# Weight tiles times q and k in a graph-attention kernel: high and low parts of q and k as one moving operand

### What does this kernel compute?

```python
def rgat_conv(x, W, q, k, b, src, dst, etype, heads, out_ch, n_nodes):
    xr = jnp.einsum('nd,rdf->rnf', x, W)        # W: 3 relations, 768 x 768
    oi = xr[etype, dst]
    oj = xr[etype, src]
    qi = oi @ q                                 # q, k: 768 x 4 (layer 1), 768 x 1 (layer 2)
    kj = oj @ k
    alpha = jax.nn.leaky_relu(qi + kj, NEG_SLOPE)
    ...
```

### What was edited?

The high and low parts of q and k are written side by side into one tile, so that wt_hi meets both in one matmul of 16 (or 4) columns, and wt_lo meets the high part alone, added onto the first half of the columns. The two halves then stand in PSUM separately. ScalarE reads the second half out (wqk_s), VectorE adds the first (wqk_f), ScalarE rounds that to wqk_hi and VectorE forms wqk_lo.

```diff
-        qk_hi = place("qk_hi", [P, K6, 2, H], F16, 158016)
-        qk_lo = place("qk_lo", [P, K6, 2, H], F16, 158144)
+        qk = place("qk", [P, K6, 2, 2 * H], F16, 158016)
...
+        wqk_s = place("wqk_s", [P, K6, 2 * R * H], F32, 132096)
+        wqk_f = place("wqk_f", [P, K6, 2 * R * H], F32, 132832)
...
@@ ScalarE, rounds of the normalising stage
                 if i == 2:
                     act.wait_ge(wt_used, WT_TILES)
-                    act.activation(wqk_hi[:, :, :], ps[:, 4, 0:K6 * 2 * R * H].rearrange("p (k n) -> p k n", k=K6), ACT.Copy, scale=SPLIT ** -2).then_inc(wqk_step, 1)
...
+                    act.activation(wqk_s[:, :, :], ps[:, 4, 0:K6 * 4 * R * H].rearrange("p (k s n) -> p k s n", k=K6, s=2)[:, :, 1, :], ACT.Copy, scale=SPLIT ** -2).then_inc(wqk_step, 1)
...
+                if i == 3:
+                    act.wait_ge(wqk_step, 4)
+                    act.activation(wqk_hi[:, :, :], wqk_f[:, :, :], ACT.Copy).then_inc(wqk_step, 1)
...
@@ VectorE, the same rounds
+                if i == 2:
+                    dve.wait_ge(wqk_step, 2)
+                    dve.scalar_tensor_tensor(wqk_f[:, :, :], ps[:, 4, 0:K6 * 4 * R * H].rearrange("p (k s n) -> p k s n", k=K6, s=2)[:, :, 0, :], SPLIT ** -2,
+                                             wqk_s[:, :, :], ALU.mult, ALU.add).then_inc(wqk_step, 1)
...
                 if i == 3:
-                    dve.wait_ge(wqk_step, 2)
-                    dve.scalar_tensor_tensor(wqk_lo[:, :, :], ps[:, 4, 0:K6 * 2 * R * H].rearrange("p (k n) -> p k n", k=K6), SPLIT ** -2, wqk_hi[:, :, :],
-                                             ALU.mult, ALU.subtract).then_inc(wqk_step, 1)
...
+                    dve.wait_ge(wqk_step, 6)
+                    dve.tensor_tensor(wqk_lo[:, :, :], wqk_f[:, :, :], wqk_hi[:, :, :], ALU.subtract).then_inc(wqk_step, 1)
...
@@ TensorE, wq_tile
-                        q_hi, q_lo = qk_hi[:, nb, :, :], qk_lo[:, nb, :, :]
+                        q = qk[:, nb, :, :]
...
-                    pe.matmul(o, hi[:, cols], q_hi, start=(t % (WT_TILES // 2) == 0 and k == 0), stop=False, skip_group_check=True)
-                    pe.matmul(o, hi[:, cols], q_lo, start=False, stop=False, skip_group_check=True)
-                    last = pe.matmul(o, lo[:, cols], q_hi, start=False, stop=(nb == K6 - 1), skip_group_check=True)
+                    pe.matmul(o, hi[:, cols], q.rearrange("p s x -> p (s x)"), start=(t % (WT_TILES // 2) == 0 and k == 0), stop=False, skip_group_check=True)
+                    last = pe.matmul(o[:, 0:2], lo[:, cols], q[:, 0, :], start=False, stop=(nb == K6 - 1), skip_group_check=True)
```

More of the change, by code:

```diff
@@ L171, in build @@
         wt_lo = [place(f"wt_lo{j}", [P, D], F16, 80384 + 1536 * j) for j in range(3)]
-        qk_hi = place("qk_hi", [P, K6, 2, H], F16, 158016)
-        qk_lo = place("qk_lo", [P, K6, 2, H], F16, 158144)
-        qk2_hi = place("qk2_hi", [P, K6, 2], F16, 158272)
-        qk2_lo = place("qk2_lo", [P, K6, 2], F16, 158336)
+        qk = place("qk", [P, K6, 2, 2 * H], F16, 158016)
+        qk2 = place("qk2", [P, K6, 2, 2], F16, 158272)
+        wqk_s = place("wqk_s", [P, K6, 2 * R * H], F32, 132096)
+        wqk2_s = place("wqk2_s", [P, K6, 2 * R], F32, 132672)
+        wqk_f = place("wqk_f", [P, K6, 2 * R * H], F32, 132832)
+        wqk2_f = place("wqk2_f", [P, K6, 2 * R], F32, 133408)
         qkn = place("qkn", [P, K6, 2, H], F32, 157696)
@@ L921, in _ @@
             pool.wait_ge(qk_ready, 66)
-            pool.tensor_copy(qk_hi[:, :, :, :], qkn[:, :, :, :]).then_inc(qk_ready, 1)
-            pool.tensor_copy(qk2_hi[:, :, :], qkn2[:, :, :]).then_inc(qk_ready, 1)
+            pool.tensor_copy(qk[:, :, 0, :].rearrange("p k (t h) -> p k t h", t=2), qkn[:, :, :, :]).then_inc(qk_ready, 1)
+            pool.tensor_copy(qk2[:, :, 0, :], qkn2[:, :, :]).then_inc(qk_ready, 1)
             pool.wait_ge(qk_ready, 68)
-            pool.tensor_tensor(qk_lo[:, :, :, :], qkn[:, :, :, :], qk_hi[:, :, :, :], ALU.subtract).then_inc(qk_ready, 1)
-            pool.tensor_tensor(qk2_lo[:, :, :], qkn2[:, :, :], qk2_hi[:, :, :], ALU.subtract).then_inc(qk_ready, 1)
+            pool.tensor_tensor(qk[:, :, 1, :].rearrange("p k (t h) -> p k t h", t=2), qkn[:, :, :, :], qk[:, :, 0, :].rearrange("p k (t h) -> p k t h", t=2), ALU.subtract).then_inc(qk_ready, 1)
+            pool.tensor_tensor(qk2[:, :, 1, :], qkn2[:, :, :], qk2[:, :, 0, :], ALU.subtract).then_inc(qk_ready, 1)
             pool.wait_ge(bias_in, 80)
@@ L1104, in _ @@
                     act.wait_ge(wt_used, WT_TILES)
-                    act.activation(wqk_hi[:, :, :], ps[:, 4, 0:K6 * 2 * R * H].rearrange("p (k n) -> p k n", k=K6), ACT.Copy, scale=SPLIT ** -2).then_inc(wqk_step, 1)
-                    act.activation(wqk2_hi[:, :, :], ps[:, 5, 0:K6 * 2 * R].rearrange("p (k n) -> p k n", k=K6), ACT.Copy, scale=SPLIT ** -2).then_inc(wqk_step, 1)
+                    act.activation(wqk_s[:, :, :], ps[:, 4, 0:K6 * 4 * R * H].rearrange("p (k s n) -> p k s n", k=K6, s=2)[:, :, 1, :], ACT.Copy, scale=SPLIT ** -2).then_inc(wqk_step, 1)
+                    act.activation(wqk2_s[:, :, :], ps[:, 5, 0:K6 * 4 * R].rearrange("p (k s n) -> p k s n", k=K6, s=2)[:, :, 1, :], ACT.Copy, scale=SPLIT ** -2).then_inc(wqk_step, 1)
+                if i == 3:
+                    act.wait_ge(wqk_step, 4)
+                    act.activation(wqk_hi[:, :, :], wqk_f[:, :, :], ACT.Copy).then_inc(wqk_step, 1)
+                    act.activation(wqk2_hi[:, :, :], wqk2_f[:, :, :], ACT.Copy).then_inc(wqk_step, 1)
             for g, (b0, b1) in enumerate(ROWS):
@@ L1620, in _ @@
                         count_part(w + 1)
-                if i == 3:
-                    dve.wait_ge(wqk_step, 2)
-                    dve.scalar_tensor_tensor(wqk_lo[:, :, :], ps[:, 4, 0:K6 * 2 * R * H].rearrange("p (k n) -> p k n", k=K6), SPLIT ** -2, wqk_hi[:, :, :],
-                                             ALU.mult, ALU.subtract).then_inc(wqk_step, 1)
-                    dve.scalar_tensor_tensor(wqk2_lo[:, :, :], ps[:, 5, 0:K6 * 2 * R].rearrange("p (k n) -> p k n", k=K6), SPLIT ** -2, wqk2_hi[:, :, :],
-                                             ALU.mult, ALU.subtract).then_inc(wqk_step, 1)
+                if i == 2:
+                    dve.wait_ge(wqk_step, 2)
+                    dve.scalar_tensor_tensor(wqk_f[:, :, :], ps[:, 4, 0:K6 * 4 * R * H].rearrange("p (k s n) -> p k s n", k=K6, s=2)[:, :, 0, :], SPLIT ** -2,
+                                             wqk_s[:, :, :], ALU.mult, ALU.add).then_inc(wqk_step, 1)
+                    dve.scalar_tensor_tensor(wqk2_f[:, :, :], ps[:, 5, 0:K6 * 4 * R].rearrange("p (k s n) -> p k s n", k=K6, s=2)[:, :, 0, :], SPLIT ** -2,
+                                             wqk2_s[:, :, :], ALU.mult, ALU.add).then_inc(wqk_step, 1)
+                if i == 3:
+                    dve.wait_ge(wqk_step, 6)
+                    dve.tensor_tensor(wqk_lo[:, :, :], wqk_f[:, :, :], wqk_hi[:, :, :], ALU.subtract).then_inc(wqk_step, 1)
+                    dve.tensor_tensor(wqk2_lo[:, :, :], wqk2_f[:, :, :], wqk2_hi[:, :, :], ALU.subtract).then_inc(wqk_step, 1)
                 if i == NB - 2:
@@ L2039, in wq_tile @@
                     if t < WT_TILES // 2:
-                        o = ps[:, 4, k * 2 * R * H:(k + 1) * 2 * R * H].rearrange("p (t x) -> p t x", t=2)[:, :, r * H:(r + 1) * H]
-                        q_hi, q_lo = qk_hi[:, nb, :, :], qk_lo[:, nb, :, :]
-                    else:
-                        o = ps[:, 5, k * 2 * R:(k + 1) * 2 * R].rearrange("p (t x) -> p t x", t=2)[:, :, r]
-                        q_hi, q_lo = qk2_hi[:, nb, :], qk2_lo[:, nb, :]
+                        o = ps[:, 4, k * 4 * R * H:(k + 1) * 4 * R * H].rearrange("p (t x) -> p t x", t=4)[:, :, r * H:(r + 1) * H]
+                        q = qk[:, nb, :, :]
+                    else:
+                        o = ps[:, 5, k * 4 * R:(k + 1) * 4 * R].rearrange("p (t x) -> p t x", t=4)[:, :, r]
+                        q = qk2[:, nb, :, :]
                     cols = slice(k * P, (k + 1) * P)
-                    pe.matmul(o, hi[:, cols], q_hi, start=(t % (WT_TILES // 2) == 0 and k == 0), stop=False, skip_group_check=True)
-                    pe.matmul(o, hi[:, cols], q_lo, start=False, stop=False, skip_group_check=True)
-                    last = pe.matmul(o, lo[:, cols], q_hi, start=False, stop=(nb == K6 - 1), skip_group_check=True)
+                    pe.matmul(o, hi[:, cols], q.rearrange("p s x -> p (s x)"), start=(t % (WT_TILES // 2) == 0 and k == 0), stop=False, skip_group_check=True)
+                    last = pe.matmul(o[:, 0:2], lo[:, cols], q[:, 0, :], start=False, stop=(nb == K6 - 1), skip_group_check=True)
                 last.then_inc(wt_used, 1)
@@ L2119, in _ @@
                     if i == NB // 2:
-                        pe.wait_ge(wqk_step, 4)
+                        pe.wait_ge(wqk_step, 8)
```

### What did one profiled run look like?

The page is one execution under the profiler, slowest core; times in us unless marked ns, Lnnn a source line. Parts: engine busy times, 40 slices in busy tenths (PEclk is TensorE's granted clock), DMA queues, the critical chain, the costliest instruction groups (busy, mean ns, idle before and its releaser), DMA issues.

```text
span 1668.4 us, 34838 instructions
## 1 busy us (share of the span) xinstructions
PE 1571.1 (94%) x10783; PEld 1138.5 (68%) x10784; DVE 1312.2 (79%) x2631; ACT 808.3 (48%) x1072; POOL 144.7 (9%) x280
## 2 busy tenths in 40 slices
PE   5899988988999999999999999989999999999987
PEld 3566666766556666699999999976555555555544
DVE  8699869989479999288898998972774477777785
ACT  6331115552235654388888888962222233333342
POOL 3000010000100000000000000000000133333340
PEclk9999999999999999999999999989999999999999
DMA  6111125420456663540132133023765521101212
GB/s 208 37 60 62 62 59 171 156 81 29 134 183 219 200 200 120 175 136 31 62 94 62 31 116 118 12 92 93 211 202 190 191 96 56 37 20 56 76 51 93
DMA packets 129296, 178.56 MB, mean 107 GB/s; under 512 B 15510, under 2 KB 100607, under 8 KB 129203
## 3 DMA queue, kind: packets, MB, share of 16 engines
q1 hardware_dynamic: 129202, 177.38, 33.8%
HBM read 120.47 MB, written 56.88 MB: 106 GB/s over the span
## 4 chain that ended last, share of the span: by engine, by line
PE 70%; issue 16%; DVE 7%; ACT 2%; DMA 2%; DVEq 1%; POOL 1%; SPq 0%; POOLq 0%; ACTq 0%
PE ps L2210 23%; PE ps L2164 14%; PE ps L2270 7%; PE ps L2269 7%; PE ps L1983 5%; PE ps L2075 3%; PE ps L1970 2%; PE ps L1971 2%; PE ps L1972 2%; DVE oh_q L1466 1%; PE ps L2281 1%; PE ps L2147 1%; DVE oh_p L1467 1%; PE ps L2026 1%; DVE stat L1435 1%
## 5 line engine op out<-in xcount | busy, mean ns | idle before, releaser
L2210 PE MATMUL ps<-xrh,pf 128*128 (+1 forms) x2400 | 397.3, 328 | 4.8 <-DVE pf L1748 4.8
L2210 PEld LDWEIGHTS ps<-xrh,pf 128*128 128x128 f32 x2400 | 390.8, 190 | 11.2 <-issue 8.8
L2269 PE MATMUL ps<-x,ph 128*128 (+1 forms) x600 | 195.3, 325 | 12.1 <-POOL pl L989 12.0
L1970 PE MATMUL ps<-w_hi,xt_hi 128*128 128x384 f16 x600 | 196.9, 328 | 10.0 <-DVE ev L1794 3.2
L1748 DVE SCALAR_TENSOR_TENSOR pf<-vb,CT 128x1260 f32<-128x1260 f32 x118 | 172.8, 1467 | 32.5 <-PE ps L2210 32.5
L1971 PE MATMUL ps<-w_lo,xt_hi 128*128 128x384 f16 x600 | 196.9, 328 | 0.0
L2270 PE MATMUL ps<-x,ph 128*128 (+1 forms) x600 | 196.7, 328 | 0.0
L1972 PE MATMUL ps<-w_hi,xt_lo 128*128 128x384 f16 x600 | 196.6, 328 | 0.0
L1466 DVE TENSOR_SCALAR oh_q<-pat,codeT,neg_w 125x630 f16<-125x630 uint16 x420 | 185.2, 441 | 13.1 <-PE ps L1983 7.2
L1744 DVE SCALAR_TENSOR_TENSOR vb<-vb,tb 128x1260 f32<-128x1260 f32 x118 | 169.9, 1466 | 12.6 <-ACT vb L1220 11.7
L1656 DVE CUSTOM_DVE_ANT_0 tt_junk<-kbc,mb 126x1260 bf16<-126x1260 f32 x120 | 169.1, 1465 | 11.7 <-issue 11.7
(11 more groups left out here) (264 smaller groups left out, 2400.4 us busy)
## 6 DMA issues: line engine op xcount, KB each, us to landing
qbc<-tq_d SPq DMA_DIRECT2D x12, 1260.0 KB, 6.3
wst<-in_L_gnn_W SPq DMA_DIRECT2D x60, 192.0 KB, 3.2
xr_d<-ev SPq DMA_DIRECT2D x60, 192.0 KB, 2.0
x_d<-ev SPq DMA_DIRECT2D x60, 192.0 KB, 2.3
mb_d<-mb SPq DMA_DIRECT2D x30, 310.1 KB
mb<-mb_d SPq DMA_DIRECT2D x30, 310.1 KB
xrh<-xr_d SPq DMA_DIRECT2D x3, 2880.0 KB, 15.5
x<-x_d SPq DMA_DIRECT2D x2, 3840.0 KB, 18.3
```

Of the source, the lines that this page charges most:

```text
L1970: pe.matmul(ps[:, bank, 0:CW], a_hi, hi[:, k, :], start=(k == 0), stop=False)
L2210: mm = pe.matmul(out[b], pf[j][:, b * DB:b * DB + P], x, start=(first and b % 2 == 0), stop=False, skip_group_check=True)
L2269: pe.matmul(ps[:, bank, 0:CW], p, cols(off, off + CW), start=start, stop=False, skip_group_check=True)
```

### What were the times without the change?

| | before |
|---|---|
| time, median of 3 (us) | 1680.54 (1675.92 to 1681.16) |
| span of the profiled execution (us) | 1668.4 |
| TensorE busy | 1571.1 us, 94% |
| VectorE busy | 1312.2 us, 79% |
| ScalarE busy | 808.3 us, 48% |
| matmuls of the weight tiles (L2046, L2047, L2048) | 3 x 216, from 249.7 to 383.9 us |
| granted TensorE clock, 270 to 360 us | 1.00 |
| VectorE busy, 288 to 308 us | 18.43 of 20 us |
| TensorE busy, 288 to 308 us | 18.65 of 20 us |

### Did it help?

Change in run time: -0.47%.

| | before | after |
|---|---|---|
| time, median of 4 runs each (us) | 1680.85 (1675.92 to 1681.47) | 1671.67 (1668.21 to 1673.72) |
| ratio, 95% interval | | 0.9953 [0.9935, 0.9971] |
| second measurement: 30 and 12 runs (us) | 1677.86 (1674.31 to 1684.03) | 1673.26 (1668.03 to 1678.56) |
| ratio, 95% interval | | 0.9972 [0.9957, 0.9988] |
| span of the profiled execution (us) | 1668.4 | 1672.0 |

The kernel is faster, by 7.9 us in the first measurement (4.9 to 10.9) and by 4.7 us in the second (2.0 to 7.2). The two profiled executions say the opposite, 3.6 us more after the change. That isn't a contradiction: TensorE's mean granted clock was 0.984 in one and 0.978 in the other, and single runs of either kernel lie up to 10 us apart. So spans are no measure here; the distance between two marks inside the touched stage, at the same clock, is one.

What follows compares the result with a forecast made beforehand. TensorE's work, then ScalarE's steps and the last QF, was taken to bound the query stage: 0.75 us per block over about 4.5 blocks, 3.4 us, less 0.4, so 3.0 us; forecast 1677.5 us, range 1672.5 to 1682.5.

Steps and rivals of the forecast that it cites:

- a small matmul costs its start, 25 ns, and 16 columns cost what 8 do: Query stage, TensorE: matmuls 25 ns each whatever their columns; six fewer per tile remove 0.15 us.
- 0.75 us less per block: Query-stage loop, 19.84 us per block: five of every six tiles lie on the loop, 0.75 us saved per block.
- VectorE can follow: Query stage: VectorE idles 1.1 us per block, so it needs 18.8 us of work against the new 19.1 us.
- The first block and the start of the second give nothing: Start of query stage: no saving while weights and wt_lo are awaited, leaving about 4.5 blocks, 3.4 us.
- the sum: Whole kernel: 3.4 us saved in the query stage less 0.4 us on VectorE, so 3.0 us, 0.2%.
- The row that the forecast read: Chain of waits of the kernel before, at 272.74 us: read as the second block's start hanging on wt_lo.
- 0.4 us lost to two more VectorE steps: Last two tiles, where VectorE sets the pace: two more small steps cost about 0.4 us; ScalarE's extra two are early enough.
- nothing later swallows the gain: After the query stage: the rest of the saving should survive, as TensorE bounds most of what follows.
- The way to a slower end: Clock sinks in more stretches and ScalarE-VectorE handovers delay yt_lo: some 5 us more, 1686 us; slower by over 0.3%: 0.07.

### Why was the prediction right in its main mechanism, too low in its size and wrong about the first two blocks?

The main cause: TensorE starts 216 small matmuls fewer, 25 ns each, and most of these starts lie in the stage that forms the queries, a loop of six blocks, on the work that sets its length. The period of a block fell from 19.84 to 19.09 us, the whole stage from 119.45 to 115.24 us at equal clocks, 4.2 us. Behind it VectorE needs 0.3 us more to hand over the summed tiles. With the third matmul put back alone, everything else as changed, the period was 19.84 us again and the ratio to the kernel before 0.9999 [0.9987, 1.0011].

- Forecast: a small matmul costs its start, 25 ns, and 16 columns cost what 8 do. Right: twelve starts took 0.28 us, 25.5 ns from one to the next.
- Forecast: 0.75 us less per block, since a block has six tiles, each six starts shorter, and one of the six stands where TensorE waits anyway. Right: 19.84 less 19.09 is 0.75 us.
- Forecast: VectorE can follow, as it needs 18.8 us per block. Right, and a little on the safe side: with only one matmul left for each 128 x 128 block of a weight tile, in place of two, VectorE set the period, at 18.45 us. So the next 0.64 us were still to be had, and no more.
- Forecast: "The first block and the start of the second give nothing, since they hang on the arrival of weights and on wt_lo". This is the step that failed. The first block saved 0.63 us and the second 0.59 us, 1.2 us together where the sum had about 0.4. The first tile's weights do arrive late, but the tiles of the first block come after them, four of them ahead of its QF steps (VectorE's steps that end a block), and nothing before these waits again. In the second block TensorE does wait for wt_lo, VectorE's low part of a weight tile, and that wait swallows the saving of the one tile ahead of it (1.95 us became 2.11 us). But it doesn't swallow what the first block gained. The wt_lo step starts 6.95 us behind the first block's last QF in the kernel before (265.79 to 272.74 us) and in the changed one (265.26 to 272.21 us) alike: VectorE does the same row of work in between, so the step comes earlier by what the first block gained. The row that the forecast read named the step that ended the wait, not what that step itself followed.
- Forecast: 0.4 us lost to two more VectorE steps, none to ScalarE's. Right: in the stage behind, two of VectorE's rounds last 6.33 us in place of one, the others 6.01 us, so 0.32 us, with no wait ahead of the new steps.
- Forecast: nothing later swallows the gain. Right as far as can be seen: 4.2 less 0.3 is 3.9 us, and the second measurement gave 4.7 us (2.0 to 7.2). In single executions the clock can take part of it back: in the two executions that give the 4.2 us, the stretch right behind the stage took 9.40 us before and 10.44 us after, at mean clocks of 0.71 and 0.55. With a mean clock of 0.83 in other executions of the two kernels it took 9.86 and 9.96 us, so at the same clock the change loses 0.1 us there. What lies between 3.9 and 4.7 us is less than these runs can tell and stays open.
- Forecast: 1677.5 us, 3.0 us less, and 79% for a change within 0.3%. The median came at 1671.67 us, 0.8 us under the range of 1672.5 to 1682.5, and the ratio of 0.9953 is a gain above 0.3%, the outcome that had been given 14%. Against the 1680.54 us known then, that ratio makes 1672.6 us, inside the range by a hair. About 0.8 us of the shortfall is the step named above. The first measurement, with 4 runs of each, overstated the gain: its changed runs stood 1.7 us low, as the slope gives for their clock, and its runs of the kernel before 1.6 us above the later mean. With 12 and 30 runs the ratio is 0.9972, 4.7 us, just within 0.3%. The forecast called 3.0 us about the spread of the runs known then; these lay 5.2 us apart (1675.92 to 1681.16 us).
- The way to a slower end, a clock that falls in more stretches and a delayed yt_lo, didn't come about: the mean clock was 0.9787 against 0.9782, and yt_lo, which VectorE writes in each round of the stage behind, started 1.5 us into the round in both kernels.

### What carries over to other kernels?

Matmuls as narrow as these, 2 to 16 columns, are paid by the start, not by the column: laying two narrow operands side by side removes a start, here at the price of two more small VectorE steps later on. The gain is starts times 25 ns on the stretches where TensorE closes the loop, up to the point where the next engine's own work sets the period. When a wait on the chain seems to cut off a gain, follow what it waits for one step further: if that hangs on the end of the block before, the gain made there passes through, and only what is saved ahead of the wait within the block is lost. And where single runs differ by more than the effect, compare marks inside the touched stage at equal granted clock, and bring the totals to one clock before a few microseconds are explained.

### What did the runs show of the hardware?

The starts of the small matmuls hardly depend on TensorE's clock here. From 252 to 256.5 us of the changed kernel's first profiled execution the granted clock was 0.50, and the timeline shows both kinds of matmul:

```profile
254.94 1.27 PE L2084 MATMUL ps<-xt_hi,w_lo 128*128 128x320 f16 x4
256.01 0.22 PE L2056 MATMUL ps<-qk,wt_hi 128*128 128x16 f16 x1
256.08 0.17 PE L2057 MATMUL ps<-qk,wt_lo 128*128 128x8 f16 x1
...
256.35 0.17 PE L2057 MATMUL ps<-qk,wt_lo 128*128 128x8 f16 x1
256.38 0.48 PE L2084 MATMUL ps<-xt_hi,w_hi 128*128 128x320 f16 x2
```

Four matmuls of 320 columns take 1.07 us (254.94 to 256.01), 267 ns each, twice the 135 ns of full clock (0.54 us for four), which is the level of 1.2 GHz. The small ones between them start 27 ns apart (256.08 to 256.35, ten distances), against 25.5 ns at full clock. So the starts that the change removes are worth about the same at either clock.

The other surprise is how much of the spread between runs goes with the clock: 1.04 us for each 0.001 of the mean granted clock, correlation -0.85 over 73 runs of four kernels. With that taken off, single runs scatter by 1.4 us (standard deviation) in place of 2.7 us.
